# Fourier attention stage: both parts of the running sum in one 128-column operand, and one output product per token tile

## The diff under test

The running sums take one stationary operand of 128 columns: the 65 real parts and the 63 imaginary parts that are not always zero. So psC holds 128 rows of 256 columns in place of 65 rows of 512, and half as many products make it. ScalarE copies it out in two pieces, the real one (65 x 256) and rows 64 to 127 to the place of the imaginary one (64 x 256). GpSimd writes its result to rows 64 to 127 of `final` and VectorE its result to rows 0 to 64, so row 64 is written twice and VectorE now waits for GpSimd before it writes. The inverse transform has all 128 rows as one operand and takes one product per token tile in place of two. One row of `total` is cleared once at the stage's start, and the constant matrix of the inverse transform is laid out to match.

```diff
@@ -1469,6 +1469,7 @@
 
 
     F2 = 2 * FREQS
+    HALF = FREQS - 1
     with ExitStack() as ctx:
         sem, sb, begin = stage(nc, m, ctx, "fft")
         kqv = sb("kqv", [P, 2, 2, 3 * F2])
@@ -1478,12 +1479,12 @@
         inverse = sb("inverse", [P, 2, 2, FREQS])
         prod = sb("prod", [P, 2, F2])
         cross = sb("cross", [P, 2, 2, FREQS])
-        kv = sb("kv", [P, 2, 2, F2])
+        kv = sb("kv", [P, 2, 2, P])
         qT = sb("qT", [FREQS, 2, 2, SEQ])
         total = sb("total", [FREQS, 2, 2, SEQ])
         straight = sb("straight", [FREQS, 2, SEQ])
-        across = sb("across", [FREQS, 2, SEQ])
-        final = sb("final", [FREQS, 2, SEQ])
+        across = sb("across", [HALF, 2, SEQ])
+        final = sb("final", [P, SEQ])
         pb = lambda n: ctx.enter_context(nc.psum_tensor(f"fft_{n}", [P, 512], F32))
         psP, psQ, psC, psX = [pb("psP0"), pb("psP1")], pb("psQ"), pb("psC"), pb("psX")
         projected, kqv_ready, dve_step, power_ready, size_ready = (
@@ -1492,7 +1493,7 @@
             sem("unit_ready"), sem("kv_ready"), sem("q_turned"), sem("qT_ready"), sem("total_ready"), sem("total_copied"),
             sem("final_ready"), sem("out_ready"), sem("x_updated"))
         pool_passed, across_ready, stats_done = sem("pool_passed"), sem("across_ready"), sem("stats_done")
-        across_step, straight_ready = sem("across_step"), sem("straight_ready")
+        across_step, straight_ready, edge_cleared = sem("across_step"), sem("straight_ready"), sem("edge_cleared")
         norm = Norm(m, sem, sb, [pb("turned0"), pb("turned1")], add_to_x=True)
         block = begin()
         plan = Plan(jobs=BATCHES, weights=1, unroll=2, first=BATCHES, rounds=0, drain=1)
@@ -1511,10 +1512,10 @@
                     wait_alone(pool, qT_ready, s.n(0, 1, 1), pool_passed)
                     if s.known(0, 1):
                         wait_alone(pool, out_ready, s.n(0), pool_passed)
-                    pool.tensor_tensor(across[:, 0, :], total[:, c, 1, :], qT[:, c, 0, :], ALU.mult).then_inc(across_step, 1)
-                    pool.tensor_tensor(across[:, 1, :], total[:, c, 0, :], qT[:, c, 1, :], ALU.mult).then_inc(across_step, 1)
+                    pool.tensor_tensor(across[:, 0, :], total[0:HALF, c, 1, :], qT[0:HALF, c, 0, :], ALU.mult).then_inc(across_step, 1)
+                    pool.tensor_tensor(across[:, 1, :], total[0:HALF, c, 0, :], qT[0:HALF, c, 1, :], ALU.mult).then_inc(across_step, 1)
                     wait_alone(pool, across_step, s.n(0, 2, 2), pool_passed)
-                    pool.tensor_tensor(final[:, 1, :], across[:, 0, :], across[:, 1, :], ALU.subtract).then_inc(across_ready, 1)
+                    pool.tensor_tensor(final[HALF:P, :], across[:, 0, :], across[:, 1, :], ALU.subtract).then_inc(across_ready, 1)
 
             pipeline(pool, plan, step)
 
@@ -1546,20 +1547,15 @@
                     if s.known(1, 1):
                         pe.wait_ge(total_copied, s.n(1))
 
-                    for i in range(2):
-                        f = slice(i * FREQS, (i + 1) * FREQS)
-                        o = psC[0:FREQS, i * SEQ:(i + 1) * SEQ]
-                        pe.matmul(o, kv[:, a, 0, f], m.upto[:, :], start=True, stop=False, skip_group_check=True)
-                        mm = pe.matmul(o[:, P:SEQ], kv[:, a, 1, f], m.upto[:, 0:P], start=False, stop=True, skip_group_check=True)
+                    pe.matmul(psC[:, 0:SEQ], kv[:, a, 0, :], m.upto[:, :], start=True, stop=False, skip_group_check=True)
+                    mm = pe.matmul(psC[:, P:SEQ], kv[:, a, 1, :], m.upto[:, 0:P], start=False, stop=True, skip_group_check=True)
                     mm.then_inc(total_ready, 1)
                 if s.has(0):
                     pe.wait_ge(final_ready, s.n(0, 1, 1))
-                    pe.wait_ge(across_ready, s.n(0, 1, 1))
                     if s.known(0, 1):
                         pe.wait_ge(x_updated, s.n(0))
                     for t in range(2):
-                        for i in range(2):
-                            mm = pe.matmul(psX[:, t * D:(t + 1) * D], final[:, i, t * P:(t + 1) * P], w.back[:, i, :], start=(i == 0), stop=(i == 1))
+                        mm = pe.matmul(psX[:, t * D:(t + 1) * D], final[:, t * P:(t + 1) * P], w.back[:, :], start=True, stop=True)
                     mm.then_inc(out_ready, 1)
 
             pipeline(pe, plan, step)
@@ -1593,7 +1589,8 @@
                         act.wait_ge(across_ready, s.n(1, 1, -1))
                     act.activation(qT[:, c, :, :].rearrange("f i t -> f (i t)"), psQ[0:FREQS, :], ACT.Copy).then_inc(qT_ready, 1)
                     act.wait_ge(total_ready, s.n(1, 1, 1))
-                    act.activation(total[:, c, :, :].rearrange("f i t -> f (i t)"), psC[0:FREQS, :], ACT.Copy).then_inc(total_copied, 1)
+                    act.activation(total[:, c, 0, :], psC[0:FREQS, 0:SEQ], ACT.Copy)
+                    act.activation(total[0:HALF, c, 1, :], psC[HALF:P, 0:SEQ], ACT.Copy).then_inc(total_copied, 1)
 
             pipeline(act, plan, step)
 
@@ -1601,8 +1598,10 @@
         def _(dve):
             def step(s):
                 if s.at == -4:
+                    dve.memset(total[HALF:FREQS, :, 1, :], 0.0).then_inc(edge_cleared, 1)
                     norm.statistics(dve)
                     norm.normalise(dve, 0)
+                    dve.wait_ge(edge_cleared, 1)
                 if s.has(1):
                     c = s.parity(1)
                     dve.wait_ge(size_ready, s.n(1, 1, 1))
@@ -1625,7 +1624,7 @@
                         dve.wait_ge(total_ready, s.n(1, 1, -1))
                     p2 = halves(prod[:, :, :])
                     dve.tensor_tensor(kv[:, c, :, 0:FREQS], p2[:, :, 0, :], p2[:, :, 1, :], ALU.subtract).then_inc(dve_step, 1)
-                    dve.tensor_tensor(kv[:, c, :, FREQS:F2], cross[:, :, 0, :], cross[:, :, 1, :], ALU.add).then_inc(kv_ready, 1)
+                    dve.tensor_tensor(kv[:, c, :, FREQS:P], cross[:, :, 0, 1:HALF], cross[:, :, 1, 1:HALF], ALU.add).then_inc(kv_ready, 1)
                 if s.has(-1):
                     b = s.batch(-1)
                     dve.wait_ge(out_ready, s.n(-1, 1, 1))
@@ -1644,7 +1643,8 @@
                     dve.wait_ge(straight_ready, s.n(0, 1, 1))
                     if s.known(0, 1):
                         dve.wait_ge(out_ready, s.n(0))
-                    dve.tensor_tensor(final[:, 0, :], straight[:, 0, :], straight[:, 1, :], ALU.add).then_inc(final_ready, 1)
+                    dve.wait_ge(across_ready, s.n(0, 1, 1))
+                    dve.tensor_tensor(final[0:FREQS, :], straight[:, 0, :], straight[:, 1, :], ALU.add).then_inc(final_ready, 1)
                 if s.has(-1):
                     dve.wait_ge(x_updated, s.n(-1, 1, 1))
                     batch_stats(dve, m, s.batch(-1)).then_inc(stats_done, 1)
@@ -1851,7 +1851,7 @@
            rot_bias=held("l3_rb", [P, 4], a["l3_rb"]), tables=held("l3_tables", [P, 2, 2, SEQ], a["c_rotary"]), exp_scale=1.0, ones_value=1.0)
     fold_in = held("fold_in", [P, 3, D], a["l2a_w"])
     dft = held("dft", [P, 2 * FREQS], a["c_dft"])
-    fa = W(kqv=sb("fa_kqv", [P, 3 * 2 * FREQS]), back=held("fa_back", [FREQS, 2, D], a["c_idft"]))
+    fa = W(kqv=sb("fa_kqv", [P, 3 * 2 * FREQS]), back=held("fa_back", [P, D], a["c_idft"]))
 
     ku = [held("k0_bytes", [P, 2, FF3 // 4], a["k0"], I32)[:, :, :].bitcast(U8), held("k1_bytes", [P, 4, FF3 // 4], a["k1"], I32)[:, :, :].bitcast(U8),
           held("k2_bytes", [P, 4, D // 4], a["k2"], I32)[:, :, :].bitcast(U8)]
@@ -1935,6 +1935,7 @@
     idft = np.stack([weight * np.cos(angle.T), -weight * np.sin(angle.T)], axis=1)
     idft[0, 1, :] = 0.0
     idft[FREQS - 1, 1, :] = 0.0
+    idft = np.concatenate([idft[:, 0, :], idft[1:FREQS - 1, 1, :]], axis=0)
     freqs = 10000.0 ** (np.arange(0, HD, 2) / HD)
     turn = (np.arange(SEQ)[None, :] * np.round(freqs)[:, None])
     cos, sin = np.cos(turn), np.sin(turn)
```

## The program it belongs to

```python
def _L2_attn_ref(x, Wq, Wk, Wv):
    EPS = 1e-08
    q = jnp.einsum('bsd,ed->bse', x, Wq)      # k, v the same with Wk, Wv
    fk = jnp.fft.rfft(k, axis=-1)
    fk = fk / (jnp.abs(fk) + EPS)
    fq = jnp.fft.rfft(q, axis=-1)
    fq = fq / (jnp.abs(fq) + EPS)
    fv = jnp.fft.rfft(v, axis=-1)
    fkv = jnp.cumsum(fk * fv, axis=-2)
    values_hat = jnp.fft.irfft(fkv * jnp.conj(fq), n=D, axis=-1)
    return x + values_hat
```

## The kernel as it stood

| | before |
|---|---|
| time, median of 3 runs (lowest, highest) | 2396.68 us (2392.45, 2397.12) |
| the profiled execution: its time, its span | 2395.96 us, 2394.1 us |
| TensorE busy (PE) | 2124.7 us, 89% |
| TensorE weight loads (PEld) | 1258.6 us, 53% |
| VectorE busy (DVE) | 1812.2 us, 76% |
| ScalarE busy (ACT) | 1459.1 us, 61% |
| GpSimd busy (POOL) | 700.9 us, 29% |
| mean granted TensorE clock | 0.933 |
| first and last start of the running-sum product (L1552) | 919.3 and 1060.5 us |

### One profiled run, no edit

One profiled execution on the slowest core, in us unless ns is written; L12 is line 12 of the kernel. 1 busy time (PEld: TensorE's weight loads), 2 busy tenths in 40 slices (PEclk: granted clock), 3 DMA queues, 4 the chain that ended last, 5 costly groups with the idle time before them and its releaser, 6 DMA issues. The chain is left out here.

```text
span 2394.1 us, 67544 instructions
## 1 busy us (share of the span) xinstructions
PE 2124.7 (89%) x21559; PEld 1258.6 (53%) x21573; DVE 1812.2 (76%) x4546; ACT 1459.1 (61%) x3719; POOL 700.9 (29%) x1237
## 2 busy tenths in 40 slices
PE   5999999986999895757999999999999968999798
PEld 4776777754445463442445555555555534444355
DVE  7878877745889446765889999999899846777564
ACT  3555656532688623322878888888888835778431
POOL 2111111102333001222433444433444235662110
PEclk9999999997899897766999999999999967999899
DMA  5000000001443000003334433444443213331000
GB/s 160 2 2 2 2 2 2 2 1 51 130 129 120 2 1 1 1 0 95 126 122 130 131 127 127 131 129 129 132 131 124 81 44 106 109 111 62 1 15 21
DMA packets 198383, 167.17 MB, mean 70 GB/s; under 512 B 15445, under 2 KB 178230, under 8 KB 198198
## 3 DMA queue, kind: packets, MB, share of 16 engines
q1 hardware_dynamic: 198198, 164.81, 21.7%
HBM read 85.42 MB, written 77.63 MB: 68 GB/s over the span
## 5 line engine op out<-in xcount | busy, mean ns | idle before, releaser
L787 DVE TENSOR_REDUCE a_rowmax<-a_psS 128x2 f32<-128x512 f32 x1536 | 963.2, 684 | 148.5 <-PE a_psS L572 144.0
L721 ACT ACTIVATE a_probs<-a_psT 128x512 f32<-128x512 f32 x1536 | 827.7, 600 | 229.4 <-PE a_psT L579 229.1
L572 PE MATMUL a_psS<-stackk,stackq 49*128 49x256 bf16 x3072 | 506.7, 282 | 48.9 <-DMA stackq<-a_negmaxT 18.0
L579 PE MATMUL a_psT<-stackq,stackk 51*128 51x256 bf16 x3072 | 482.4, 275 | 3.2 <-ACT a_probs L721 2.9
L623 PE MATMUL a_psO<-a_probs,values 128*32 128x256 f32 x6144 | 413.7, 387 | 2.1 <-ACT a_probs L721 2.1
L572 PEld LDWEIGHTS a_psS<-stackk,stackq 49*128 49x128 bf16 x3072 | 221.5, 96 | 307.6 <-DVE a_rowmax L787 118.9
L623 PEld LDWEIGHTS a_psO<-a_probs,values 128*32 128x32 f32 x6144 | 160.9, 109 | 146.5 <-issue 55.6
L1075 ACT ACTIVATE a_probs<-a_psS,a_negmax 128x256 f32<-128x256 f32 x256 | 121.3, 474 | 182.6 <-DVE a_negmax L1099 182.6
L579 PEld LDWEIGHTS a_psT<-stackq,stackk 51*128 51x128 bf16 x3072 | 216.7, 95 | 24.8 <-ACT a_probs L721 12.1
L959 POOL TENSOR_TENSOR a_vr<-a_v,a_rsum 128x256 f32<-128x256 f32 x128 | 80.0, 625 | 391.7 <-DVE a_rsum L1160 371.4
L853 POOL COPY a_xcur<-xT 128x256 f32 (+1 forms) x96 | 38.2, 398 | 520.1 <-ACT values L739 394.4
(11 more groups left out here) (281 smaller groups left out, 3918.7 us busy)
## 6 DMA issues: line engine op xcount, KB each, us to landing
a_scratch<-a_parts SPq DMA_DIRECT2D x192, 192.0 KB, 2.3
stackq<-a_scratch SPq DMA_DIRECT2D x192, 192.0 KB
stackk<-a_scratch SPq DMA_DIRECT2D x192, 192.0 KB
a_scratch<-a_parts SPq DMA_DIRECT2D x192, 128.0 KB, 2.3
a_scratch<-a_parts SPq DMA_DIRECT2D x192, 64.0 KB, 1.9
stackq<-a_negmaxT SPq DMA_DIRECT2D x192, 8.0 KB
x<-in_x SPq DMA_DIRECT2D x4, 512.0 KB, 6.0
out<-x SPq DMA_DIRECT2D x8, 256.0 KB, 2.3
```

Of the source, the lines that this page charges most:

```text
L572: return pe.matmul(psS[score_bank(s, u)[0]][:, t * SEQ:(t + 1) * SEQ], stackq[r:r + MAX_ROW, b, pr, t * P:(t + 1) * P], stackk[r:r + MAX_R ...
L579: return pe.matmul(psT[shifted_bank(s, u)[0]][:, t * SEQ:(t + 1) * SEQ], stackk[r:r + ZERO_ROW, b, pr, t * P:(t + 1) * P], stackq[r:r + ZE ...
L721: act.activation(probs[:, h, :], psT[shifted_bank(s, u)[0]][:, :], ACT.Exp, scale=w.exp_scale).then_inc(exp_done, 1)
L787: dve.tensor_reduce(rowmax[:, s.parity(1), u, :], psS[score_bank(s, u)[0]][:, :].rearrange("p (t k) -> p t k", t=2), AX_X, ALU.max).then_i ...
```

## Timing with the edit

New time over old: 0.9957, so close to no change.

The changed kernel takes 2388.51 us, the median of 12 runs (2382.03 to 2391.98), against 2397.02 us for the kernel before, also the median of 12 runs (2392.45 to 2404.83). The ratio is 0.9957, with a 95% interval of 0.9945 to 0.9969: faster, by 8.5 us in the medians. The ratios in this document are estimates of their own and not quotients of the medians beside them (that quotient is 0.9964 here); by the ratio the gain is 10.3 us.

A forecast was written before the change was run, and what follows sets the result against it. The prediction took TensorE's part, including the running sums, to end last in the Fourier stage's loop. 15 steps at 0.5 us gave 7.5 us, the ends 1 us: 8.5 us less, 2388.2 us, 8 times in 10 between 2380 and 2396.

The forecast's parts named there:

- The loop: Fourier stage: VectorE's size, TensorE's turns, projections and running sums, ScalarE's copy and next size form one loop, 9.81 us a step.
- The output product: Inverse transform on TensorE: halved, but its time falls into the wait for the next batch, paying only behind the last batch.
- The ends of the stage: Last batch: about 1 us gained from the halved inverse transform; VectorE's new wait for GpSimd an estimated 0.5 us.
- The gain in a step: Fourier steps: halved running sums save about 1.2 us at the low clock; 0.5 us a step net taken, not 1.1.
- The clock: TensorE in the Fourier stage: a shorter burst holds the 1.2 GHz level more, slowing projections that now run fast.
- VectorE's limit: Fourier steps that already run fast: VectorE soon becomes the limit; no separate size given.
- The second copy: ScalarE's copy of the running sums in two pieces: at most 0.23 us more a step, taken as 0.1.
- The sum: Whole kernel: 15 steps give 7.5 us, the stage's ends 1 us, together 8.5 us less, or 2388.2 us.

## Review

### Why the prediction came out right

The kernel got faster by 8.5 us in the medians, from 2397.02 to 2388.51 us, where 8.5 us had been forecast. The main cause is the one that was named: TensorE makes the running sums of a batch with half the products, and the next batch could not start before those sums were copied out. The numbers that show it: with the merged sums alone, and the inverse transform as before, the kernel took 2386.96 us at a ratio to before of 0.9953 (0.9936 to 0.9970), and the changed kernel made to issue those products twice took 2403.57 us at 1.0019, both beside a kernel before of 2400.19 us.

Point by point:

- **The loop.** The forecast put VectorE's size, TensorE's queue up to the sums, the copy of the sums and the next square root on one loop. Right. It is closed by the order of instructions on ScalarE, not by data: the square root does not need the sums, it only stood behind their copy. With the root placed right behind the squares the kernel took 2371.47 us with merged sums and 2369.75 us with the old ones. There the merged sums are worth nothing in the step, which falls to 7.76 us in both.
- **The output product.** It was said to fall into TensorE's wait. Right for the step: with it alone the kernel took 2398.53 us, ratio 0.9996.
- **The ends of the stage.** About 1 us was to be gained behind the last batch, and 0.5 us lost there to VectorE's new wait for GpSimd; the sum then used 1 us for the ends and left the 0.5 us out. Both sizes came true at the last batch: from the first output product to the addition it was 2.08 us before and 1.26 us after, and from the end of GpSimd's part to the first output product 0.11 us before and 0.61 us after. What the forecast left out is that the last batch's running sums (2.62 to 1.44 us) and the output product of the batch before it (1.95 to 1.20 us) also lie behind the last size operation. So the ends, the clearing counted, gave 2.1 us in each of two pairs of traces.
- **The gain in a step.** 1.1 us was worked out and 0.5 us forecast, with the difference charged to a lower TensorE clock and to VectorE's limit. Measured in two pairs of traces: 0.87 and 0.71 us. The sums went from about 2.0 to 0.97 us a step (means of six steps in a row each, between 966 and 1017 us). So the step gained more than was forecast, and the deduction was too large.
- **The clock.** This step of the forecast failed for the change as made. A shorter burst of work on TensorE was to be granted the low clock more of the time. The granted clock from 920 to 1030 us was 0.75 and 0.71 in the two traces before and 0.77 and 0.76 in those after, and the projections' mean record went from 808 and 825 ns to 771 and 782 ns. That the clock matters in this loop was right: with useless products put into TensorE's wait it rose to 0.91 and the kernel took 2379.45 us. And what was forecast does show elsewhere: with the square root moved ahead of the copy of the sums, the kernel with merged sums was granted 0.73 and the one with the old sums 0.89, and the two took the same time (2379.87 and 2380.46 us).
- **VectorE's limit.** Right and visible: steps of 8.14 us end with no idle time on VectorE before its size operation, so part of the 1.04 us by which TensorE's sums are shorter is not used there.
- **The second copy.** 0.1 us a step was forecast. ScalarE's timeline shows 0.18 us in the changed kernel and 0.05 us for two copies of the same rows. Two copies in the kernel before took 2402.46 us, ratio 1.0018, or 2 to 4 us more, and the timeline accounts for 0.8 us; the same program measured against itself gave 0.9978, so this excess stays open.
- **The sum.** The agreement to a tenth of a microsecond is partly luck. The stage, the clearing counted, became shorter by 15.2 and 12.8 us in two pairs of traces, against 8.5 us forecast, and in another comparison the whole became shorter by 17.1 us (ratio 0.9913, 0.9888 to 0.9938). The parts outside the stage, in which nothing was changed, scatter: over 14 profiles the part ahead of it took 894 to 905 us and the part behind it 1324 to 1335 us. In the first pair they were 2.6 and 3.8 us longer after the change; in the second pair they were 5.1 us shorter and 2.0 us longer. So the gain in the medians lies between 8 and 17 us, and the traces of the stage speak for the middle or upper part of that. The two terms that were too small, 7.5 us for the steps against 13.1 and 10.7 us and 1 us for the ends against 2.1 us, were hidden by this scatter.

### What to carry to other kernels

Halving the work of a busy engine pays only while that work ends last in the loop, so look at what closes the loop before making the work smaller. Here it was the queue order of a third engine: moving one square root ahead of copies it did not depend on took the kernel before to 2369.75 us, beside 2400.59 us without the move, which is more than the rewritten operand gave (8.5 and 17.1 us in two comparisons), and left nothing for that rewrite to gain in the step. When two kernels come out equal, look at the granted clock of both before calling the difference between them worthless: at 0.73 against 0.89, as with the first move of the root, the clock was part of the result. Work off the loop can still pay at the end of the stage, where nothing hides it.

### What the runs showed of the hardware

- TensorE's clock changes within a step between its two levels. A running-sum product record of 256 columns started 0.43 us before the next at 1.2 GHz (granted 0.50 from 974.90 to 976.10 us in the changed kernel) and 0.22 us at 2.4 GHz (granted 1.00 from 984.35 to 984.95 us). More work on TensorE raised its clock: 2.0 us a step of products on constants, placed in its wait, raised the granted clock from 0.77 to 0.91 and cut the step from 8.49 to 8.00 us. The same program meets the changes at other places in another execution: in one trace of the kernel before a short pair of steps, with the sums at the high clock, began at the eighth step, in another at the sixth and at the twelfth. The Trainium skill, in "TensorE: Matmul & The Clock Gate", section "Part 1: The HAM clock gate", says of the start of a kernel that the number of products at the low clock differs between runs of the same kernel. That the place differs is what the two traces of the kernel before show too, in the middle of a kernel; its start was not looked at.
- A float32 product with a stationary operand of 128 columns took as long as one with 65: in both kernels the 256-column records started 0.43 us apart at 1.2 GHz and 0.22 us apart at 2.4 GHz. With the same number of products, a batch's sums took 1.31 us with 128 columns against 1.30 us with 65 at the high clock, and 2.72 against 2.62 us at the low one. The load of the weights did take longer, 0.34 against 0.23 us at the low clock, and was all but hidden beside the products.
- An activation of 64 rows and 256 columns, read from row 64 up and written to row 0 up, started 0.39 us behind the one before it; one of 65 rows from row 0, in the kernel with two copies of the same rows, 0.28 us.
- VectorE's operations with GpSimd's products beside them were stretched: two products of 128 x 260 took 1.44 us in place of 0.77 us (and 0.94 us with GpSimd beside a part of them), products of 128 x 130 took 0.81 us in place of 0.28 us. The reciprocal kept its 1.78 us beside the same work. The Trainium skill, in "GPSIMD Engine Reference", section "Specifications", says that GpSimd shares its memory interfaces with VectorE and contends with VectorE instructions that have two SBUF inputs or run in a 2-port mode. For the products and the reciprocal the traces agree. Operations with one tensor as input were stretched as well: four of the normalisation took 1.63 us in place of 1.10 us, and the size operation up to 0.82 us in place of 0.30 us, though most size operations beside GpSimd kept 0.30 us. In which mode they ran, no run shows.
